# A selective scan in a four-layer kernel: PSUM copies moved from ScalarE to VectorE, and six GpSimd waits removed

**Trace summary.** One profiled execution on the slowest core, in us unless ns is written; L12 is line 12 of the kernel. 1 busy time (PEld: TensorE's weight loads), 2 busy tenths in 40 slices (PEclk: granted clock), 3 DMA queues, 4 the chain that ended last, 5 costly groups with the idle time before them and its releaser, 6 DMA issues. The chain is left out here.

```text
span 3109.6 us, 41474 instructions
## 1 busy us (share of the span) xinstructions
PE 2491.2 (80%) x11156; PEld 1752.4 (56%) x11174; DVE 1971.5 (63%) x3189; ACT 1247.5 (40%) x2248; POOL 1523.4 (49%) x1246
## 2 busy tenths in 40 slices
PE   5877865597119689989999974889989989999686
PEld 2322322375117566667677753768777777877443
DVE  6999999866018434654444445675676676565596
ACT  3555554233005332221111112545545545555365
POOL 2655556503750456665665626654654655444110
PEclk8989899788559899999999986999999999999899
DMA  5979889425543698986777755444443543342101
GB/s 175 298 258 288 258 271 278 153 112 201 222 169 136 241 307 264 305 283 221 256 237 239 234 165 156 140 134 133 141 141 102 166 139 116 95 136 82 54 0 54
DMA packets 271514, 572.07 MB, mean 184 GB/s; under 512 B 27008, under 2 KB 92672, under 8 KB 270608
## 3 DMA queue, kind: packets, MB, share of 16 engines
q1 hardware_dynamic: 218096, 381.54, 37.4%
q0 software_dynamic: 44032, 167.80, 16.3%
q10 hardware_dynamic: 9248, 21.11, 2.0%
HBM read 361.69 MB, written 208.67 MB: 183 GB/s over the span
## 5 line engine op out<-in xcount | busy, mean ns | idle before, releaser
L547 POOL TENSOR_TENSOR b_u<-du,bc 128x1024 f32<-128x1024 f32 x128 | 301.1, 2353 | 236.2 <-DVE c_state L618 122.5
L401 PE MATMUL ps_y<-c_state,ident 128*128 128x512 f32 x512 | 271.2, 657 | 157.7 <-DVE c_state L618 157.6
L1897 ACT ACTIVATE prob<-ps_s,neg,q_rs 128x512 f32<-128x512 f32 x256 | 197.1, 774 | 335.1 <-DVE neg L2077 328.5
L1414 PE MATMUL ps_o<-w_dn,hid_t 96*128 x632 | 307.6, 610 | 0.0
L1981 POOL TENSOR_SCALAR prob<-prob,rden 128x512 f32<-128x512 f32 x256 | 175.5, 696 | 257.9 <-DVE rden L2085 257.9
L609 DVE TENSOR_TENSOR_SCAN state<-ps_decay,b_u 128x1024 f32<-128x1024 f32 x128 | 292.5, 2285 | 11.0
L401 PEld LDWEIGHTS ps_y<-c_state,ident 128*128 128x128 f32 x512 | 93.2, 199 | 318.0 <-DVE c_state L618 239.1
L1450 ACT ACTIVATE silu_g<-ps_gu 128x192 f32<-128x192 f32 x159 | 52.6, 331 | 546.1 <-PE ps_gu L1395 542.4
L463 ACT ACTIVATE ps_decay<-delta,a_neg 128x511 f32<-128x511 f32 x256 | 165.9, 681 | 225.5 <-DVE state L609 225.2
L1395 PE MATMUL ps_gu<-w_gu_high,rows_t_high 128*128 (+1 forms) x636 | 229.9, 362 | 10.7 <-POOL w_gu_low L1279 8.9
L1279 POOL TENSOR_TENSOR w_gu_low<-raw_gu,w_gu_high 128x1536 fp32r<-128x1536 f32 x64 | 222.2, 3472 | 11.7 <-POOL w_gu_high L1277 11.7
(11 more groups left out here) (331 smaller groups left out, 6009.9 us busy)
## 6 DMA issues: line engine op xcount, KB each, us to landing
bc<-bc_dram SPq DMA_DIRECT2D x128, 512.0 KB, 6.0
raw_gu<-in_gate_up POOLq DMA_DIRECT2D x64, 768.0 KB, 5.3
rows<-rows_dram SPq DMA_DIRECT2D x160, 256.0 KB, 3.9
y_dram<-y SPq DMA_DIRECT2D x158, 256.0 KB, 3.1
rows_dram<-zeros SPq DMA_DIRECT2D x46, 768.0 KB
w_q<-wq_dram SPq DMA_DIRECT2D x64, 512.0 KB, 3.8
w_o<-wo_dram SPq DMA_DIRECT2D x16, 2048.0 KB
w_dn<-in_down POOLq DMA_DIRECT2D x64, 384.0 KB, 5.8
```

Source lines behind the costliest of these rows:

```text
L401: mm = pe.matmul(ps_y[e][:, :], c.ident[:, :], c_state[:, q % 2, g, :], start=False, stop=False)
L547: pool.tensor_tensor(out=b_u[:, q % 2, :, :], in0=slot(du, n).rearrange("p (a l) -> p a l", a=1).broadcast_to([P, G, SEQ]), in1=bc[:, g % ...
L1414: mm = pe.matmul(ps_o[par][:, :], hid_t[par][:, k, :], w_dn[:, ds1(slot), k, :].rearrange("p a f -> p (a f)"), start=k == 0, stop=k == 1)
L1897: act.activation(prob[:, qt, :], ps_s[qt % 2][:, :], ACT.Exp, scale=q_rs[:, k % 2, qt:qt + 1], bias=neg[:, qt:qt + 1], accum_out=den[:, qt ...
```

**Timings so far.**

- time, median of 3 runs: 3110.12 us (3098.14 to 3111.18)
- profiled execution, own time: 3111.18 us
- profiled execution, span: 3109.6 us
- busy over the whole span: TensorE, VectorE, ScalarE, GpSimd: 80%, 63%, 40%, 49%
- scans of the state-space stage start at: 62.5 to 574.8 us
- busy in 60 to 580 us: TensorE, VectorE, ScalarE, GpSimd: 376.70, 506.72, 271.05, 296.02 us
- 16 DMA engines, mean busy share in 60 to 580 us: 0.83

**Reference program.**

```python
def _ssm_forward(hidden_states, z, in_proj_w, conv_w, conv_b, x_proj_w, dt_proj_w, dt_proj_b, A_log, D):
    x = jnp.einsum('ed,bld->bel', in_proj_w, hidden_states)          # b 4, l 512, e 512, d 256
    xp = jnp.pad(x, ((0, 0), (0, 0), (DC - 1, 0)))                   # DC 4
    xc = jax.lax.conv_general_dilated(xp, conv_w[:, None, :], window_strides=(1,), padding='VALID', dimension_numbers=('NCH', 'OIH', 'NCH'), feature_group_count=DI)
    u = jax.nn.silu(xc + conv_b[None, :, None])
    x_dbl = jnp.einsum('ke,bel->bkl', x_proj_w, u)
    dt_lo = x_dbl[:, :DR]                                            # DR 16
    Bm = x_dbl[:, DR:DR + DS]                                        # DS 16
    Cm = x_dbl[:, DR + DS:]
    delta = jax.nn.softplus(jnp.einsum('er,brl->bel', dt_proj_w, dt_lo) + dt_proj_b[None, :, None])
    A = -jnp.exp(A_log)

    def step(state, xs):
        d_t, B_t, C_t, u_t = xs
        dA = jnp.exp(d_t[..., None] * A)
        state = state * dA + (d_t * u_t)[..., None] * B_t[:, None, :]
        y_t = jnp.einsum('ben,bn->be', state, C_t)
        return (state, y_t)
    ...
    y = y + D[None, :, None] * u
    y = y * jax.nn.silu(z)
    return jnp.swapaxes(y, 1, 2)
...
x = x + _L0_xattn_ref(ctx_1024, _layernorm(x, axis=-1), ...)
x = x + _L0_ffn_ref(...)
x = x + _L1_xattn_ref(...)
x = x + _L1_ffn_ref(...)
```

**Change tried.** The copies of x (12 of them, at steps 5, 7, 8, 9) and of the projection (3, at step 21) for the batches after the first move from ScalarE to VectorE, at steps 2, 4, 5, 6 and 18. GpSimd's waits for VectorE's sums, `after_sums`, are removed.

```diff
         @block.scalar
-            def keep_x(b, ec, out):
-                act.wait_ge(x_made, b * EC + ec + 1)
-                act.wait_ge(delta_made, (b - 1) * EC + ec + 1)
-                act.activation(x_pad[:, ec, TAPS - 1:], out[:, :], ACT.Copy).then_inc(x_copied, 1)
-
-            def keep_dbc(b, out):
-                act.wait_ge(dbc_made, b + 1)
-                act.wait_ge(dbc_stored, b * 16)
-                act.wait_ge(v_made, b * EC)
-                act.activation(dbc[:, :], out[0:DR + 2 * DS, :], ACT.Copy).then_inc(dbc_copied, 1)
...
-                if s in (5, 7, 8, 9):
-                    ec = (5, 7, 8, 9).index(s)
-                    keep_x(nb, ec, bank[ec // 2 % 2 if ec < 3 else 0])
-                if s == 21:
-                    keep_dbc(nb, bank[0])
...
         @block.gpsimd
-            def after_sums(b, s):
-                n = (b + 1) * EC
-                if b > 0 and s == 0:
-                    waits(delta_made, b * EC + 4)
-                if b > 0 and s == 1:
-                    waits(du_made, b * EC + 4)
-                if b < 0 or b + 1 == BATCH:
-                    return
-                if s in (26, 30):
-                    waits(both_made, n + (s - 26) // 2 + 2)
-                if s in (27, 31):
-                    waits(rest_made, n + (s - 27) // 2 + 2)
-                if s == 28:
-                    waits(delta_made, n + 2)
-                if s == 29:
-                    waits(du_made, n + 2)
...
                 waits(product_made, q - 2)
-                after_sums((q - 3) // STEPS, (q - 3) % STEPS)
                 pool.tensor_tensor(out=b_u[:, q % 2, :, :],
...
         @block.vector
-            def keep_x_first(ec, out):
-                dve.wait_ge(x_made, ec + 1)
+            def keep_x(b, ec, out):
+                dve.wait_ge(x_made, b * EC + ec + 1)
+                wait(dve, delta_made, (b - 1) * EC + ec + 1)
                 dve.tensor_copy(x_pad[:, ec, TAPS - 1:], out[:, :]).then_inc(x_copied, 1)
 
-            def keep_dbc_first(out):
-                dve.wait_ge(dbc_made, 1)
+            def keep_dbc(b, out):
+                dve.wait_ge(dbc_made, b + 1)
+                wait(dve, dbc_stored, b * 16)
+                wait(dve, v_made, b * EC)
                 dve.tensor_copy(dbc[:, :], out[0:DR + 2 * DS, :]).then_inc(dbc_copied, 1)
...
+                if s in (2, 4, 5, 6):
+                    ec = (2, 4, 5, 6).index(s)
+                    keep_x(nb, ec, bank[ec // 2 % 2 if ec < 3 else 0])
+                if s == 18:
+                    keep_dbc(nb, bank[0])
```

More of the change, by code:

```diff
@@ L690, in _ @@
             for ec in range(EC):
-                keep_x_first(ec, first_bank[ec])
+                keep_x(0, ec, first_bank[ec])
             dve.wait_ge(x_loaded, 16)
@@ L700, in _ @@
             dve.tensor_scalar(out=vare[:, :], in0=bn2[:, :, 1], scalar1=EPS, scalar2=None, op0=ALU.add).then_inc(n_eps, 1)
-            keep_dbc_first(bank[0])
+            keep_dbc(0, bank[0])
             dve.wait_ge(n_rooted, 1)
```

**Estimate beforehand.** VectorE was taken to bound the stage; copies of 6 and 5 us and 43 us from the removed waits made 54 us, less 7 for late transfers: 3110 + 47 = 3157 us, range 3128 to 3174.

**Outcome.** Slower: a run takes 1.5% more time than it did.

The changed kernel takes 3148.91 us (median of 4 runs, 3145.41 to 3159.24); the kernel before took 3104.13 us beside it (4 runs, 3091.56 to 3111.18). The ratio is 1.0151, with a 95% interval of 1.0122 to 1.018: slower by 1.5%, some 45 us. The ratios and intervals in this document are estimated from all the runs of a comparison and need not equal the quotient of its two medians. The profiled execution took 3152.23 us with a span of 3150.8 us, against a span of 3109.6 us before.

A forecast was written before the change was run, and what follows sets the result against it.

The forecast's parts named there:

- The bound: From 62 to 580 us VectorE bounds; a microsecond added lengthens the kernel by nearly one, ScalarE's relief pays nothing.
- The mechanism: Beside a running GpSimd multiply, VectorE operations on SBUF alone stand still, PSUM readers don't; one sum of two gets through.
- The price of one meeting: At each removed wait: sums end at about 3.2 us instead of 1.2, product regains 0.2 to 0.3, net 1.8 us.
- The number of places: GpSimd no longer holds back in 24 places of the stage; at 1.8 us a place, 43 us.
- The deduction for late transfers: 7 us taken off the 54 us of added time, for transfers that came late before and now have time.
- The copies: On VectorE, 12 copies of x at 0.5 us each, 6 us; 3 of the projection at 1.8 us each, 5 us.
- The other side: VectorE, first at its sums, keeps GpSimd out; with copies at 0.3 us, about 3106 us; within 0.5%: chance 0.13.

**Why the prediction was right, and where two of its terms were off.**

**Main cause.** The kernel became 1.5% slower (ratio 1.0151, 1.0122 to 1.018) because GpSimd's multiplies, no longer held back by the removed waits, now run beside VectorE's softplus sums, and each such meeting keeps VectorE, the engine that bounds this stage, standing for about 2 us. With the waits alone removed the kernel before took 3141.22 us against 3098.84, a ratio of 1.0121, which is about four fifths of the loss. With the copies alone moved the ratio was 1.003. The end of the stage moved by 39.1 us with the waits alone, by 7.6 with the copies alone and by 43.7 with both.

**The bound: right.** The prediction said that time added to VectorE's queue between 62 and 580 us would lengthen the kernel nearly one for one, and that ScalarE's relief pays nothing. VectorE's terms in the stage (sums +43.0, products -11.1, copies +10.2, idle time before the copies +6.1, before the scans -2.0, before `X` -0.5, overlap of each of the 15 copies with its neighbour -0.08 each) sum to 44.5 us; the stage's end moved by 43.7 us. So VectorE's time accounts for the loss to within 0.8 us, and ScalarE's relief gave back next to nothing.

**The mechanism: right, but for the order in nine places.** It said that a VectorE operation on SBUF alone stands still until a running GpSimd multiply is over, that one reading PSUM does not, and that one sum of a pair would get through before the multiply. In the changed kernel a pair takes 3.45 us instead of 1.28. The pair starts at 177.19 us, the multiply at 177.45, and the multiply ends at 180.09; the second sum ends 0.55 us later. That one sum gets through first holds for 12 of the 21 pairs that were held up. In the other nine the multiply began first, 0.34 or 0.35 us ahead of the pair in eight of them, and the first sum stood; these eight pairs took 3.15 to 3.17 us. That it is the operand's memory which decides, and not the place or the order of the queues, was shown with the logarithm kept in PSUM: the same two subtractions took 1.27 us beside a multiply of 2.36 us that began as long before them as it does in the changed kernel. The Trainium skill, in "SBUF — State Buffer", section "Who interferes with whom", says that a VectorE instruction with two SBUF inputs contends with a GpSimd instruction that reads SBUF, since its second input comes through the read interface that they share, and that one with a single SBUF input, outside the modes that use both ports, does not; the six subtractions of 673 to 680 ns with one input in PSUM, and the held-up ones of up to 2839 ns with both in SBUF, agree. The same section counts `tensor_scalar` among the operations that can take the shared pair, and `den`, with one SBUF input, agrees too: its mean went from 414 to 1492 ns.

**The price of one meeting: close.** Predicted were 2.0 us on the sums and 0.2 to 0.3 us back on the product behind. The sums grew by 43.0 us in 21 places, 2.05 us each; the products fell by 7.3 us (175.5 to 168.2) with the waits alone removed, 0.35 us a place. That is 1.7 us a place, where 1.8 were predicted.

**The number of places: wrong, 21 and not 24.** The prediction took each of the 24 waits as one that held GpSimd back. At step 29 the multiply that follows works on the next batch, so it waits for the first `du` anyway. In the changed kernel that pair still took 1.28 us (190.57 to 191.85), with the multiply starting at 191.62 behind the first of the two. Three places fall away, about 5 us of the 43.

**The deduction for late transfers: wrong.** The prediction took off 7 us, as transfers that used to come late would have time to land. No row behind the prediction showed that much. GpSimd's idle time for the loads of `bc` was 21.3 us before, 22.0 after, and 23.9 with the waits alone removed; it didn't shrink. A late load puts the multiply late, and the multiply then holds up a product. The products longer than 1.56 us, nearly all of them behind a late load, had lost 7.4 us over the plain 1.27 before, 8.4 with the waits alone removed, 5.5 with the copies alone moved and 5.1 in the changed kernel. So at most 2.3 us came back, and not by the removed waits. None of the late loads before lay in steps 26 to 1, the ones that grew. This error of 5 to 7 us and that of the places, about 5 us, have opposite signs and nearly cancel: that the forecast of 47 us more came so near the measured 45 is partly luck.

**The copies: near, a little too high.** Predicted were 6 us for the 12 copies of x and 5 us for the 3 of the projection, 11 us. With only these moved the kernel took 9 us more (ratio 1.003, interval 1.0013 to 1.0048), and the stage grew by 7.6 us. The projection copy waited 1.73 us each time for TensorE's eight matmuls, as the trace of the kernel before had let one expect. With that copy one step later, 5.2 us of stalls went but 2.2 us of other waits came in their place, and the stage became 2.5 us shorter.

**The other side.** The strongest way to no change was that VectorE, first at its sums, would keep GpSimd out until the last of them. It doesn't: GpSimd gets in between two sums that stand back to back in the queue, or ahead of both. With the logarithm kept in PSUM the time of a single run didn't fall, though the stage was 3.3 us shorter; a difference that small can't be told in one run here.

**What to carry to other kernels.**

A wait that seems idle on an engine with slack can be the schedule: here six waits, met 24 times and binding 21 times, kept GpSimd's multiplies under the scans, which read PSUM and don't mind them (2.28 us with a multiply beside them and without), and away from sums that read SBUF alone. Before such a wait is removed, look at what would then run side by side, and look for the cost in longer instructions, not in idle time. Count the places where a removed wait really binds, as another wait of the same instruction may hold it anyway; and where a copy moves to the bounding engine, put it a step behind its producer, which took 2.5 us off the stage here.

**What the runs showed of the hardware that was not expected.**

GpSimd was held up too. At the six pairs where a sum with two tensors in SBUF had started about 0.26 us before the multiply, the multiply took 2.63 or 2.64 us instead of 2.35, about the time until that sum was over, and then went ahead of the next sum of VectorE's queue. Beside `den`, which reads one tensor and takes 0.41 us, it took 2.36 or 2.37, hardly longer. The Trainium skill says in "SBUF — State Buffer", section "Who interferes with whom", that the order of issue decides who blocks; the trace agrees: with the sum first the multiply took 2.64 us, with the multiply first it took 2.35 and the sum stood. The trace also shows that the order counts for each instruction by itself: in the 12 pairs whose first sum was ahead of the multiply, the second never was.
